# Stack loads of two self-attention stages as one transfer for each 16-row part, and the row-maxima transfers of the second layer moved and divided

### What is the reference?

```python
def attention(x, ctx, Wq, Wk, Wv, Wo, bo, heads):      # layer 1: ctx = layer_norm(x), heads = 20, dh = 16
    q, k, v = fq_sym(x @ Wq), fq_sym(ctx @ Wk), fq_sym(ctx @ Wv)   # rounded to 8 bits
    ...
    scores = jnp.einsum('bhnd,bhmd->bhnm', q, k) * dh ** (-0.5)
    w = fq_zero(jax.nn.softmax(scores, axis=-1))       # needs the sum and maximum over every row
    ...
def _attn(x, ctx, wq, wk, wv, wo, bo, heads):          # layer 2, in float
    ...
    sim = jnp.einsum('bhid,bhjd->bhij', q, k) * scale
    a = jax.nn.softmax(sim, axis=-1)
    out = jnp.einsum('bhij,bhjd->bhid', a, v)
```

### Which lines change?

A stack load was one transfer over all parts, with the part as the outer dimension; it becomes one transfer for each part of 16 rows, each with its own increment of the semaphore, and the waits count three (layer 1) or twelve (layer 2, for the two stacks of a group together) of them. In s2a `place_rows` becomes three transfers, one for each of the three rows, and the one of group 0 is issued after the stacks of three groups, ahead of the stacks of the fourth group and of the weights.

```diff
 def load_stack(sp, stack, first, parts, g, loaded):
-    r = parts.shape[0]
-    src = parts.rearrange("r (g d a) s -> r g d (a s)", d=DH, a=GH)[:, g]
-    rows = stack[first * DH:(first + r) * DH, :, :].rearrange("p a s -> p (a s)")
-    sp.dma_start(rows, src).then_inc(loaded, 16)
+    src = parts.rearrange("r (g d a) s -> r g d (a s)", d=DH, a=GH)
+    for r in range(parts.shape[0]):
+        rows = stack[(first + r) * DH:(first + r + 1) * DH, :, :].rearrange("p a s -> p (a s)")
+        sp.dma_start(rows, src[r, g]).then_inc(loaded, 16)
...
-            sp.wait_ge(ahead, 16 * 4)
+            sp.wait_ge(ahead, 16 * 4 * NQ)
...
-                pe.wait_ge(loaded[n % 2], 16 * 2 * (n // 2 + 1))
+                pe.wait_ge(loaded[n % 2], 16 * 2 * NQ * (n // 2 + 1))
...
-    per_load = 16 * 3
+    per_load = 16 * (2 * NQ + 1)
...
-    per_load = 16 * 2 * len(qparts)
+    per_load = 16 * 2 * sum(q.shape[0] for q in qparts)
...
             def place_rows(g):
                 sp.wait_ge(c_copied, g + 1)
-                sp.dma_start(qs[g % NB][nr:rows, :, :].rearrange("c h (t q) -> c (h t) q", q=P),
-                             crows[:, g % 2, :]).then_inc(placed[g % 2], 16)
+                for c in range(3):
+                    sp.dma_start(qs[g % NB][nr + c:nr + c + 1, :, :].rearrange("c h (t q) -> c (h t) q", q=P),
+                                 crows[c * NC:(c + 1) * NC, g % 2, :]).then_inc(placed[g % 2], 16)
...
-            for g in range(NB):
+            for g in range(NB - 1):
                 load(g)
+            place_rows(0)
+            load(NB - 1)
             weights.load(sp)
-            place_rows(0)
...
-                    pe.wait_ge(placed[g % 2], 16 * (g // 2 + 1))
+                    pe.wait_ge(placed[g % 2], 16 * 3 * (g // 2 + 1))
```

### What does the profiler show before the change?

The page is one execution under the profiler, slowest core; times in us unless marked ns, Lnnn a source line. Parts: engine busy times, 40 slices in busy tenths (PEclk is TensorE's granted clock), DMA queues, the critical chain, the costliest instruction groups (busy, mean ns, idle before and its releaser), DMA issues. The chain is left out here.

```text
span 2720.7 us, 26648 instructions; the slowest of 8 cores (2660.4 to 2720.7 us)
## 1 busy us (share of the span) xinstructions
PE 2246.2 (83%) x8684; PEld 863.9 (32%) x8684; DVE 1874.6 (69%) x2701; ACT 1737.2 (64%) x2666; POOL 406.9 (15%) x396
## 2 busy tenths in 40 slices
PE   7998957999999999778889898974369897686797
PEld 4556740111111111022233343441033572123344
DVE  1683337999999999968899998966851114572414
ACT  2123427999999999979999999945831020453202
POOL 0120012112111250010000101015810112001001
PEclk7789985555555555589999999985579956897697
DMA  4202001110110110021112111111050002103000
GB/s 106 80 25 97 1 21 56 40 38 26 45 39 27 51 39 22 25 59 34 33 35 54 41 35 52 34 26 78 26 153 0 0 29 71 39 13 98 15 0 10
DMA packets 57364, 113.99 MB, mean 42 GB/s; under 512 B 10061, under 2 KB 41869, under 8 KB 52205
## 3 DMA queue, kind: packets, MB, share of 16 engines
q1 hardware_dynamic: 57225, 112.29, 13.8%
HBM read 78.22 MB, written 26.12 MB: 38 GB/s over the span
## 5 line engine op out<-in xcount | busy, mean ns | idle before, releaser
L958 PE MATMUL s1m_ps_rows<-s1m_mks,s1m_mqs 48*128 48x512 bf16 x1280 | 659.0, 617 | 110.1 <-DMA s1m_mks<-ints 46.2
L969 DVE TENSOR_REDUCE s1r_ntops<-s1m_ps_rows 128x1 f32<-128x1024 f32 x640 | 724.1, 1206 | 29.8 <-PE s1m_ps_rows L958 29.8
L975 ACT ACTIVATE s1m_ps_rows<-s1m_ps_rows,s1r_ntops 128x1024 f32<-128x1024 f32 x640 | 696.4, 1088 | 35.4 <-DVE s1r_ntops L969 35.4
L1348 ACT ACTIVATE s1a_w<-s1a_ps_keys 128x1024 f32<-128x1024 f32 x640 | 594.1, 1095 | 26.6 <-PE s1a_ps_keys L1246 21.9
L1363 DVE TENSOR_SCALAR s1a_wq<-s1a_w 128x1024 bf16<-128x1024 f32 x640 | 436.5, 708 | 71.1 <-ACT s1a_w L1348 68.0
L1246 PE MATMUL s1a_ps_keys<-s_arena 128*128 128x512 bf16 x1280 | 373.1, 385 | 28.0 <-ACT s1a_w L1348 16.3
L958 PEld LDWEIGHTS s1m_ps_rows<-s1m_mks,s1m_mqs 48*128 48x128 bf16 x1280 | 82.5, 107 | 686.2 <-ACT s1m_ps_rows L975 617.6
L1260 PE MATMUL s1a_ps_z<-s1a_wq,s1a_vs 128*32 128x512 bf16 x1280 | 127.9, 390 | 34.2 <-DVE s1a_zs L1369 21.4
L2644 DVE TENSOR_REDUCE s2a_halves<-s2a_ps_m 128x1 f32<-128x512 f32 x160 | 102.0, 686 | 77.1 <-PE s2a_ps_m L2531 76.2
L1246 PEld LDWEIGHTS s1a_ps_keys<-s_arena 128*128 128x128 bf16 x1280 | 91.7, 98 | 183.5 <-ACT s1a_w L1348 100.3
L975 ACT ACTIVATION_READ_ACCUMULATOR s1m_ps_rows<-s1m_ps_rows,s1r_ntops 128x1 f32 x640 | 123.3, 193 | 0.0
(11 more groups left out here) (299 smaller groups left out, 3019.2 us busy)
## 6 DMA issues: line engine op xcount, KB each, us to landing
s_arena<-ints SPq DMA_DIRECT2D x40, 384.0 KB
ints<-s1m_stage SPq DMA_DIRECT2D x12, 768.0 KB, 17.4
s1m_mqs<-ints SPq DMA_DIRECT2D x20, 384.0 KB
s1m_mks<-ints SPq DMA_DIRECT2D x20, 384.0 KB
s1x_X<-in_x_dram SPq DMA_DIRECT2D x4, 1280.0 KB, 12.3
x<-s1x_X SPq DMA_DIRECT2D x4, 1280.0 KB, 10.1
s_arena<-s1a_zs SPq DMA_DIRECT2D x80, 64.0 KB, 2.3
exps<-k1s_e SPq DMA_DIRECT2D x8, 640.0 KB, 3.0
```

Of the source, the lines that this page charges most:

```text
L958: last = nc.tensor.matmul(ps[:, m % 4, c * 512:(c + 1) * 512], qs[n % 2][:, h, t * P:(t + 1) * P], ks[n % 2][:, h, c * 512:(c + 1) * 512], ...
L969: dve.tensor_reduce(ntops[:, m:m + 1], ps[:, m % 4, :], AX_X, ALU.max, negate=True).then_inc(topped, 1)
L975: act.activation(ps[:, m % 4, :], ps[:, m % 4, :], ACT.Exp, bias=ntops[:, m:m + 1], accum_out=sums[:, m:m + 1]).then_inc(exped, 1)
L1348: act.activation(w[:, n % 4, :], ps_s[:, n % SB, :], ACT.Exp).then_inc(exped, 1)
```

### How long did it take before?

| | us |
|---|---|
| time, median of 3 runs (lowest to highest) | 2707.33 (2701.55 to 2725.64) |
| the profiled execution, its own time | 2722.44 |
| its span (core 6, the slowest; the others from 2660.4) | 2720.7 |
| TensorE matmuls, busy | 2246.2 (83%) |
| VectorE, busy | 1874.6 (69%) |
| ScalarE, busy | 1737.2 (64%) |
| TensorE idle before the matmuls of L958 (s1m), put down to a stack load | 46.2 of 110.1 |
| a 16-row transfer of 64 KB between on-chip tiles (`zs` of s1a), issue to landing | 2.3 |

### Faster or slower?

Change in run time: -1.5%.

| | before | after |
|---|---|---|
| time, median of 4 runs each, us | 2704.44 | 2666.52 |
| lowest run, us | 2699.83 | 2658.77 |
| ratio, 95% interval | | 0.9854 (0.9804 to 0.9904) |
| span of the profiled execution, slowest core, us | 2720.7 | 2666.3 |
| TensorE waiting for the first stacks of s1m, median of the 8 cores, us | 48.4 | 40.0 |

The change made the kernel 1.5% faster, 39 us by the ratio (26 to 53), against a forecast of 32 us (2675 us).

What follows compares the result with a forecast made beforehand. It took TensorE, VectorE or ScalarE to be busy nearly throughout once a stage runs, transfers setting the pace only at starts. 8 + 24 - 1.5 = about 31 us off 2707 gave 2676; predicted 2675 us, range 2660 to 2694.

Steps and rivals of the forecast that it cites:

- The start of the maxima stage of layer 1: Start of s1m: loads spread over all 16 engines let matmuls start near 415.5 instead of 423.8, 8 us less.
- The start of the attention of layer 2: Start of s2a: the 5.8 us wait for first stacks and TensorE's 18.5 us for the placing go; 24 us together.
- The step that missed: Later placings in s2a: three transfers instead of one delay each by 1.4 us, perhaps one waited for; 1.5 us lost.
- a higher clock without the pause in layer 2: In s2a: without the pause, a higher clock may add 1 or 2 us of gain.
- The loads inside the stages: Loads inside s1m and s1a, and those handed between them, were hidden and stay so: no gain there.
- the way to a slower kernel: In s1a: extra issues make SyncE late, 18 loads end 2.8 us later, 50 us in all, about 2726 us; held unlikely.

### Why was the prediction right, and where it missed?

The main cause of the 1.5% is the number of DMA engines that a stack load runs on. Before, a load of layer 1 was one transfer whose outermost dimension was the three bf16 parts; while only such loads ran the DMA share was 0.19, three of 16 engines (the packet records show three packets under way at a time), at 66 GB/s, and at the start of the maxima stage, beside a small store, 0.19 at 70. After, with a transfer for each 16 rows, it is 0.78 at 122 GB/s in that same place. That it is the outer dimension and not the number or size of transfers is shown by two kernels: with three transfers for each stack that each still went over all parts the share stayed at 0.20 and the wait at the start of the maxima stage of layer 1 at 46 us, and with a single transfer of the same size described as 48 outer rows (overlapping ones, so that the kernel computes other numbers) the share was 0.80 and the wait 39 us, against 48 before and 40 after. The Trainium skill states this rule on its page "DMA: Bandwidth & Descriptors", in "Why a DMA increments its semaphore by 16 and not by 1": the engines used are the largest number up to 16 that divides the slowest dimension larger than 1 of both sides. By that rule, 3 and 48 give three engines and 16 or 48 on both sides give 16, and the shares of 0.19 to 0.20 and of 0.78 to 0.80 agree.

The forecast was 2675 us, in a range of 2660 to 2694, by the same mechanism: it read the share of 0.19 as one engine for each part, and it looked for the gain only where a stage starts. It named three terms.

- The start of the maxima stage of layer 1 was to give 8 us. It gave 8.4 (48.4 to 40.0 us, medians of the eight cores). The size came out right by luck. The six transfers were issued in 2.7 us instead of the 4.1 assumed (up to 0.42 us each, not 0.69), but the last landed about 5.6 us after its issue, not 2.3: the forecast took the latency of one 64 KB transfer and left no time to move 768 KB, for which 122 GB/s give an estimate of 6.4 us. So the first matmul came 8.3 us after the first load and not 6.5. On the core that the forecast was read from, the wait fell by about 6.5 us only (46.2 to 39.7); that core had waited least before, and on the others the old start was up to 4.6 us longer.
- The start of the attention of layer 2 was to give 5.8 us for the first stacks and 18.5 us for the placing of the maxima rows. The waits were 6.5 us and, as the longest single one, 18.5 us in the median of the cores, and both went. The forecast argued the second by the new place of the placing in the queue. That was sufficient but not needed: with the loads alone split, and the placing behind four groups and the weights as before, the kernel took 2664.4 us, ratio 0.986 (0.982 to 0.991), the same as the whole change; with the placing alone moved and divided the ratio was 0.995 (0.991 to 0.999). The two halves take away the same wait, so their gains do not add up.
- The step that missed: dividing each placing in three was to delay a later one by 1.4 us and cost 1.5 us in all. Instead that wait, 1.7 to 3.8 us on the cores of before, went as well. It was the wait for the rows of the third group, whose placing is issued behind the stacks of the fifth, and it hung on those slow loads and not on its own issue: with the placing alone moved and divided it was still there, 2.0 to 3.4 us on seven of the eight cores, and with quick loads it was gone, whether the placing was divided or not. Three transfers did take longer to issue, 1.8 us in place of 0.8 to 0.9, but with quick loads no matmul waited for that: from the writing of the first rows to the first scores it was 5.1 us with either.

The forecast also gave 1 or 2 us to a higher clock without the pause in layer 2, and next to nothing of it can be seen: from the first to the last scores of that layer the granted clock was 0.97 to 0.98 on cores 0 to 3 where it was 0.96, and the stretch, less the wait in it for the third group's rows, took 123.5 to 125.3 us where it took 124.2 to 125.1. The loads inside the stages were expected to stay hidden, and did: the maxima stage took 722.3 us with either, and the attention stage of layer 1 had 613 to 619 us from its first to its last scores matmul in both traces. So the way to a slower kernel that the forecast named, SyncE getting late by four more issues for each group and the time 2726 us, did not come about; SyncE waits for other engines for some 480 us of that stage.

The three waits together are 35.9 us of the 39 measured (26 to 53). The rest can't be told from noise here: from the last scores of layer 1 to the first maxima of layer 2, almost all of it work that the change doesn't touch, it was 464 to 493 us on the eight cores before and 459 to 493 after.

### What carries over to other kernels?

Where one transfer gathers several blocks, look at the outermost dimension of both sides: if it is 3, the transfer runs on three engines, and a DMA share near 3/16 while only such transfers run shows it. Make that dimension a multiple of 16 (16 and 48 were measured here), or issue one transfer for each block. Expect the gain where loads are waited for, at the starts of stages and for small urgent transfers queued behind them; here 100 of 110 stack loads were divided, and of the waits of matmuls for loads only three shrank by more than 5 us. And when a change has two halves that cure the same wait, time each alone before keeping both.

### What did the runs show of the hardware?

- Four to five times the engines did not give as much more rate: 70 GB/s at a share of 0.19 is 23 GB/s for each busy engine, 122 GB/s at 0.78 is 10 (70 / (0.19 x 16) and 122 / (0.78 x 16)). Engine time of the queue rose from 13.8% to 19.7% of the span for the same 112.3 MB. What holds the rate at 122 to 148 GB/s when the eight cores load at the same time was not tried.
- The issue of a stack load was cheaper on more engines, not dearer with more rows: SyncE needed 0.69 us for 48 rows on three engines, 0.42 us for 16 rows on 16, and 0.34 to 0.41 us for 48 rows in one transfer on 16. Its stalls of 2.7 to 5.9 us on single loads at the start of the attention of layer 2 disappeared with the quick loads.
- Other transfers gained as well: the stores of rounded chunks, unchanged themselves, landed in 7.0 us instead of 17.4 (about 12 us with three transfers for each stack on the old three engines). They share the queue with the stack loads; that this is the reason was not tried alone.
